# A state-space layer ahead of attention: the first norm moved into the last chunks, PSUM repacked, the second swap moved behind the first product

### What is the reference?

```python
dtA = A * dt[:, None]                       # H=128 channels, N=64 states, complex
Cc = Bc[None, :, :] * (x[..., 0] + 1j * x[..., 1]) * (jnp.exp(dtA) - 1.0) / A
V = jnp.exp(dtA[:, :, None] * ell)          # ell = 0..1023
h = 2.0 * jnp.einsum('chn,hnl->chl', Cc, V).real          # (16, 128, 1024)
h = h + attention(layernorm(h), w_qkv, b_qkv, w_out, b_out)   # 32 heads, causal, ALiBi
h = h + ffn(layernorm(h), gate_w, base_w, base_b, lora_A, lora_B)
# layernorm: (x - mean) / sqrt(var + 1e-05) over the 1024 features
```

### What does the change do?

The product for the second half's swap moves behind chunk 0's products, and both swaps use PSUM banks 0 and 1. A chunk's result is packed into half of one bank (bank 3 or 2, alternating) where it was spread over two, so that the norm's mean, variance and reciprocals have banks 1 and 3. Half 0's mean is formed after chunk 4, its variance after chunk 6 and thus ahead of the last chunk; centring, squares, the table load for the square root and the root move up in the lists of VectorE and ScalarE. VectorE multiplies chunk 0 ahead of its work for the second swap. The rounding of weight units 0 and 1 moves from the last chunks to places around the first swap's copy.

```diff
-    mean_at, var_at, nwt, rec = ([banks[:, bank + 2 * h, n * P:(n + 1) * P] for h in range(2)] for bank, n in ((4, 0), (5, 0), (5, 1), (5, 2)))
+    LN_BANK, OUT_BANK = (1, 3), (3, 2)
+    mean_at, var_at, nwt, rec = ([banks[:, bank, n * P:(n + 1) * P] for bank in LN_BANK] for n in range(4))
...
+    def out_at(k):
+        return banks[:, OUT_BANK[k % 2], 0:SC * CB * NA // 2]
...
         add_turns(1)
+        dve.wait_ge(decayed, 1)
+        multiply(0)
         decay_e(1)
-        dve.wait_ge(decayed, 1)
         for k in range(NCH):
-            multiply(k)
+            if k:
+                multiply(k)
             if k + AHEAD < NCH:
                 add_turns(k + AHEAD)
-        mean_off(0)
+            if k == NCH // 2 + 1:
+                mean_off(0)
         scale(0)
...
             nc.scalar.copy(channels(E2, h).rearrange("p (q a) s -> p q a s", q=2),
-                           banks[:, 2 * h:2 * h + 2, :].rearrange("p q (a s) -> p q a s", s=HS)).then_inc(e2_ready, 1)
+                           banks[:, 0:2, :].rearrange("p q (a s) -> p q a s", s=HS)).then_inc(e2_ready, 1)
...
-            got = banks[:, 2 * (k % 2):2 * (k % 2) + 2, :].rearrange("p b (q x) -> p (b q) x", x=P)
+            got = out_at(k).rearrange("p (q x) -> p q x", x=CB * NA)
...
         sines(0)
         squares(0)
+        weight_high(nc, act, M, S, 0)
         e_swapped(0)
+        weight_high(nc, act, M, S, 1)
         sines(1)
-        e_swapped(1)
         for k in range(NCH):
             if k + 1 < NCH:
                 squares(k + 1)
+            if k == NCH - 2:
+                square(0)
             if k:
                 leave(k - 1)
+            if k == 1:
+                e_swapped(1)
             if k + AHEAD < NCH:
                 sines(k + AHEAD)
-            if k >= NCH - 2:
-                weight_high(nc, act, M, S, k - (NCH - 2))
-        square(0)
-        nc.scalar.activation(M.spare[:, :], M.phase[:, 0:1], ACT.Sqrt)
+            if k == NCH - AHEAD - 1:
+                nc.scalar.activation(M.spare[:, :], M.phase[:, 0:1], ACT.Sqrt)
+        root(0)
         leave(NCH - 1)
-        root(0)
         weight_high(nc, act, M, S, 2)
...
-        for h in range(2):
+        def swap_halves(h):
             pe.wait_ge(e1_ready, h + 1)
+            if h:
+                pe.wait_ge(e2_ready, h)
             for q in range(2):
-                ins = nc.tensor.matmul(banks[:, 2 * h + q, :], M.swap[:, :],
+                ins = nc.tensor.matmul(banks[:, q, :], M.swap[:, :],
                                        channels(E1, h)[:, q * NA // 2:(q + 1) * NA // 2, :], start=True, stop=True)
             ins.then_inc(swapped, 1)
...
+        swap_halves(0)
         for k in range(NCH):
             pe.wait_ge(v_ready, k + 1)
             pe.wait_ge(parts, k + 1)
-            if k == 1:
-                pe.wait_ge(e2_ready, 2)
...
+                at = out_at(k)[:, q * CB * NA:(q + 1) * CB * NA]
...
-                        ins = nc.tensor.matmul(banks[e * NB:(e + 1) * NB, 2 * (k % 2) + q // 4, (q % 4) * P:(q % 4) * P + CB * NA],
+                        ins = nc.tensor.matmul(at[e * NB:(e + 1) * NB, :],
...
             ins.then_inc(filled, 1)
-            if k == NCH - 3:
-                pe.wait_ge(summed, NCH)
+            if k == 0:
+                swap_halves(1)
+            if k == NCH // 2:
                 pe.wait_ge(freed, NCH // 2)
                 average(M.H, 0, mean_at, averaged)
-        pe.wait_ge(squared, 1)
-        average(M.sq, 0, var_at, varied)
+            if k == NCH - 2:
+                pe.wait_ge(squared, 1)
+                average(M.sq, 0, var_at, varied)
...
-                    ins = nc.tensor.transpose(banks[:, 2 + 2 * c + d // 4, d % 4 * P:(d % 4 + 1) * P], M.H[:, d, c, :], M.ident[:, :])
+                    ins = nc.tensor.transpose(banks[:, 4 + 2 * c + d // 4, d % 4 * P:(d % 4 + 1) * P], M.H[:, d, c, :], M.ident[:, :])
...
-            nc.scalar.copy(M.h2[:, q // 2, q % 2 * OH:(q % 2 + 1) * OH], banks[:, 2 + q, :]).then_inc(M.h_turned, 1)
+            nc.scalar.copy(M.h2[:, q // 2, q % 2 * OH:(q % 2 + 1) * OH], banks[:, 4 + q, :]).then_inc(M.h_turned, 1)
```

More of the change, by code:

```diff
@@ L562, in leave @@
             act.wait_ge(filled, k + 1)
-            got = banks[:, 2 * (k % 2):2 * (k % 2) + 2, :].rearrange("p b (q x) -> p (b q) x", x=P)
+            got = out_at(k).rearrange("p (q x) -> p q x", x=CB * NA)
             for odd_s in range(2):
                 for odd_a in range(2):
-                    src = got[odd_s * NB:(odd_s + 1) * NB, :, 0:CB * NA]\
+                    src = got[odd_s * NB:(odd_s + 1) * NB, :, :]\
                         .rearrange("p q (c a e) -> p q c a e", c=CB, e=2)[:, :, :, :, odd_a]
@@ L626, in _, with average @@
             nc.tensor.matmul(banks[:, 3, :], M.mean_w[:, :], spread(M.mean_w[:, :], 1, 4), start=True, stop=True)
-        for h in range(2):
+        def swap_halves(h):
             pe.wait_ge(e1_ready, h + 1)
+            if h:
+                pe.wait_ge(e2_ready, h)
             for q in range(2):
-                ins = nc.tensor.matmul(banks[:, 2 * h + q, :], M.swap[:, :],
+                ins = nc.tensor.matmul(banks[:, q, :], M.swap[:, :],
                                        channels(E1, h)[:, q * NA // 2:(q + 1) * NA // 2, :], start=True, stop=True)
             ins.then_inc(swapped, 1)
-        def average(source, h, out_at, done):
+        def average(source, h, into, done):
             for d in range(DK):
-                ins = nc.tensor.matmul(out_at[h], M.mean_w[:, :], source[:, d, :, h * HS:(h + 1) * HS],
+                ins = nc.tensor.matmul(into[h], M.mean_w[:, :], source[:, d, :, h * HS:(h + 1) * HS],
                                        start=(d == 0), stop=(d == DK - 1))
             ins.then_inc(done, 1)
+        swap_halves(0)
         for k in range(NCH):
```

### Where does the old version spend its time?

One profiled execution on the slowest core, in us unless ns is written; L12 is line 12 of the kernel. 1 busy time (PEld: TensorE's weight loads), 2 busy tenths in 40 slices (PEclk: granted clock), 3 DMA queues, 4 the chain that ended last, 5 costly groups with the idle time before them and its releaser, 6 DMA issues.

```text
span 243.4 us, 4653 instructions; the slowest of 8 cores (235.4 to 243.4 us)
## 1 busy us (share of the span) xinstructions
PE 203.0 (83%) x1711; PEld 174.4 (72%) x1711; DVE 148.8 (61%) x441; ACT 145.3 (60%) x347; POOL 134.5 (55%) x128
## 2 busy tenths in 40 slices
PE   0005838999997499999979889999999999959995
PEld 0002314999997389899869889999987688848895
DVE  4999995765410947801354576767758264998612
ACT  2499942999958617614737697677958804803000
POOL 2000029888288350898970499757798980783000
PEclk9999995755575589999999999999999999988999
DMA  6940004000290000369005969118039207200202
GB/s 154 312 154 0 0 1 171 3 3 4 79 268 0 0 3 0 95 150 269 8 3 176 302 214 307 42 34 312 5 124 289 113 0 259 86 3 0 86 3 86
DMA packets 4630, 25.05 MB, mean 103 GB/s; under 512 B 640, under 2 KB 1024, under 8 KB 2048
## 3 DMA queue, kind: packets, MB, share of 16 engines
q1 hardware_dynamic: 4608, 24.76, 31.7%
HBM read 23.71 MB, written 1.05 MB: 102 GB/s over the span
## 4 chain that ended last, share of the span: by engine, by line
PE 59%; DMA 8%; DVE 8%; ACT 7%; issue 5%; SPq 0%; DVEq 0%; ACTq 0%
PE banks L879 20%; PE banks L652 10%; DMA w_raw<-weights 8%; PE banks L983 7%; PE banks L943 6%; PE banks L636 5%; ACT at_scores L1090 3%; PE banks L907 2%; ACT w_high L158 2%; PE banks L630 2%; PE banks L925 1%; PE banks L898 1%; DVE s_e L458 1%; DVE ff_normed L1262 1%; PE banks L1000 1%
## 5 line engine op out<-in xcount | busy, mean ns | idle before, releaser
L166 POOL TENSOR_TENSOR w_low<-w_raw,w_high 128x512 fp32r<-128x512 f32 x68 | 89.8, 1356 | 48.9 <-ACT w_high L158 48.9
L336 POOL TENSOR_TENSOR s_w<-s_g,s_e 128x256 f32<-128x256 f32 x32 | 24.5, 802 | 35.1 <-DVE s_g L491 32.2
L158 ACT CAST w_high<-w_raw 128x2048 fp32r<-128x2048 f32 x20 | 37.8, 1906 | 6.5 <-DMA w_raw<-weights 6.4
L879 PE MATMUL banks<-x_high,w_low 128*128 128x256 f32 x128 | 33.0, 294 | 0.0
L879 PE MATMUL banks<-x_high,w_high 128*128 128x256 f32 x128 | 31.5, 282 | 0.0
L652 PEld LDWEIGHTS banks<-s_w,s_v 128*64 128x64 f32 x512 | 28.8, 205 | 1.7 <-issue 1.7
L652 PE MATMUL banks<-s_w,s_v 128*64 128x32 f32 x512 | 29.1, 293 | 0.0
L1090 ACT ACTIVATE at_scores<-at_scores,at_minima 128x128 f32<-128x128 f32 x64 | 24.9, 391 | 3.6 <-DVE at_minima L1187 3.6
L626 PE MATMUL banks<-mean_w 128*128 128x512 f32 x14 | 8.6, 780 | 21.0 <-DVE s_e L434 21.0
L879 PEld LDWEIGHTS banks<-x_high,w_low 128*128 128x128 f32 x128 | 24.3, 190 | 1.4 <-issue 1.2
L879 PEld LDWEIGHTS banks<-x_high,w_high 128*128 128x128 f32 x128 | 24.4, 191 | 0.1
(11 more groups left out here) (200 smaller groups left out, 438.4 us busy)
## 6 DMA issues: line engine op xcount, KB each, us to landing
w_raw<-weights SPq DMA_DIRECT2D x20, 1024.0 KB, 8.7
out<-ff_result SPq DMA_DIRECT2D x3, 256.0 KB, 2.1
ff_lora_a_gate<-la_gate SPq DMA_DIRECT2D x1, 544.0 KB, 11.5
at_out_b<-out_b SPq DMA_DIRECT2D x1, 512.0 KB, 4.7
ff_base_b<-base_b SPq DMA_DIRECT2D x1, 512.0 KB, 6.0
ff_lora_b<-lora_bt SPq DMA_DIRECT2D x1, 512.0 KB, 12.3
s_pack<-pack SPq DMA_DIRECT2D x1, 448.0 KB, 5.1
out<-ff_result SPq DMA_DIRECT2D x2, 128.0 KB, 1.7
```

What stands on the lines that cost most here:

```text
L158: nc.scalar.copy(M.high[k][:, :], M.raw[k][:, :]).then_inc(S.w_high, 1)
L166: ins = nc.gpsimd.tensor_tensor(out=M.low[k][:, piece], in0=M.raw[k][:, piece], in1=M.high[k][:, piece].bitcast(F32), op=ALU.subtract)
L336: ins = ptt(out=w[k % NW][:, :, c, :], in0=spread(G[:, c, chunk(k)], 2, NA), in1=E[:, :, chunk(k)].rearrange("p a s -> p s a"), op=ALU.mult)
L879: ins = nc.tensor.matmul(*operands, start=(m == 0), stop=(m == ALL3 - 1))
```

### How long did it take before?

| What | Before |
|---|---|
| Median of 3 runs | 245.38 us (245.37 to 245.79) |
| The profiled execution's own time | 245.09 us |
| Span of the profiled core (core 1, the slowest) | 243.4 us |
| Spans of the eight cores | 235.4 to 243.4 us |
| Mean granted TensorE clock of the cores | 0.900 to 0.964 |
| PE busy | 203.0 us (83%) |
| VectorE busy | 148.8 us (61%) |
| ScalarE busy | 145.3 us (60%) |
| GpSimd busy | 134.5 us (55%) |

### What happened to the run time?

Change in run time: -1.6%.

The changed kernel takes 240.82 us (median of 4 runs, 240.32 to 241.08) against 245.38 us before; the ratio is 0.9844, with a 95% interval of 0.9801 to 0.9887. The profiled execution took 240.81 us, and its slowest core, core 3, spans 239.1 us (243.4 before, on core 1). Busy times hardly moved: TensorE 202.8 us, VectorE 147.6, ScalarE 144.6, GpSimd 135.5. The work is the same; its waits are not.

The account below looks back on a forecast made before the run. TensorE was taken to set the pace where the change acts: 4.7 us of waits saved, 0.6 us lost at the front, 4.1 us less, plus 0.3 us from the clock. Forecast 241.0 us, range 239.2 to 242.9.

Parts of the forecast that it names:

- term of 4.7 us for the two pauses: TensorE around the first variance: the change removes the 1.03 us wait before it and the 3.65 us idle after it.
- one chunk of 3.6 us covers the chain of root, reciprocal and scaling: End of the chunks: root, reciprocal and scaling run under the last chunk, 3.6 us, about the 3.65 us wait.
- the loss at the front: TensorE's first work becomes chunk 0, needing GpSimd's first four products at 38.15 us; second swap began at 37.5; 0.6 us lost.
- 4.1: Sum up to the first projection: 4.1 us less, starting near 78.3 us instead of 82.4, with everything later moving along.
- the clock: First projection matmuls: TensorE runs into them without a pause, so a higher clock may add a gain of 0.3 us.
- The way to a slower kernel that was named: Chunks: ScalarE, not TensorE, paces them, 3.8 + 2.4 us come in, time about 247 us; slower given 0.04.

### Why was the prediction right in its sum, and where its terms were off?

The forecast was 241.0 us (239.2 to 242.9), 4.4 us less than before; 240.82 us were measured. The direction and the main mechanism hold, but two terms were mis-sized, and together with a gain that isn't the change's they nearly cancel. That the sum came out within 0.2 us is in part luck.

**The main cause is shown: the first norm's variance, root and scaling now run under the last chunk.** Before, TensorE stood 3.65 us between the variance and the first projection, waiting for root, reciprocal and scaling. With only the variance and the root put back behind the last chunk, and every other part of the change kept, that pause is back (3.64 us) and the kernel takes 245.69 us, ratio 1.001 to the kernel before (0.9984 to 1.0037). The prediction's term of 4.7 us for the two pauses (1.03 us ahead of the variance, 3.65 behind it) is right: the changed kernel has neither. The claim that one chunk of 3.6 us covers the chain of root, reciprocal and scaling held, but with next to nothing to spare: on seven of the eight cores the first projection starts 0.10 or 0.11 us after the scaled x_high is there, and the hand-over took the same 0.10 us in the kernel before, where TensorE stood waiting for it.

**The step that failed: the loss at the front.** The prediction said that chunk 0, now TensorE's first work behind the first swap, waits for GpSimd's first four products until 34.91 + 9.71 / 3 = 38.15 us, and that this costs 0.6 us. On the profiled core (core 3) chunk 0 began at 39.92 us and chunk 1 at 46.39; before, on core 1, chunk 1 began 21.66 / 6 = 3.6 us after chunk 0's start at 41.24, at 44.85: 1.5 us lost (1.2 in the mean of the eight cores, 45.45 us for 44.26). Two things were missing. A third of twelve products isn't the time of the first four, for one of these took 1.75 us where the three others took 0.76 or 0.77, so the four took 3.92 us; the trace before has the same slow product among its first four. And GpSimd also needs ScalarE's copy of the first swap. On four cores, the profiled one among them, that swap took 3.4 to 3.7 us, most of it at a granted clock of 0.50; there GpSimd waited for the copy, began at 35.5 to 36.3 us, and chunk 0 began at 39.6 to 40.4. On the other four the swap took 1.98 us at a clock of 1.00; GpSimd began at 34.3 to 34.8 us, released by VectorE, and chunk 0 began at 38.3 to 38.8. On the profiled core, 4.68 - 1.54 = 3.1 us, less 0.35 us by which mainly the chunk products ran longer there, give the 2.79 us by which the first projection really came earlier, not 4.1 (3.1 in the mean of the cores).

**Mis-sized the other way: the clock.** It was put at 0.3 us. The stretch from the first projection to the first scores fell from 34.20 to 33.47 us, 0.7 us (0.6 in the mean of the cores): the first eight products took 3.60 us instead of 3.75, and the mean behind them 1.95 instead of 2.53. Another 0.66 us on the slowest core come from the last stretch, the feed-forward. There the core profiled before was an outlier (37.15 us; 35.4 to 35.6 on its seven neighbours), and in the mean of the cores this stretch didn't get shorter. So this isn't a part of the change, and it brought the forecast nearer than its terms were.

**The way to a slower kernel that was named didn't come.** ScalarE was to pace the chunks because the second swap's copy, the table load and the squares stand in its list. That copy waited 1.17 us, but the four chunks behind it took 14.46 us, 3.6 each as before.

**What the prediction didn't see: one part of the change loses what another gains.** It treated the swap's new place as a fixed cost of 0.6 us. With the second swap put back ahead of chunk 0 and all else kept, the kernel took 238.94 us, ratio 0.9741 (0.9700 to 0.9783) to before, about 2.5 us less than the changed kernel by the two ratios. Ahead of chunk 0 most of the swap runs in time in which TensorE has nothing else, for it waits for VectorE and GpSimd there whatever the order: with the swap first, chunk 0 begins 1.0 us later (40.27 us for 39.30, means of the cores), but chunk 1 1.6 us earlier (43.88 for 45.45). The products from the first mean to the first projection also ran 1.0 us shorter without a pause, at a higher clock: the first mean took 2.82 us for 3.65, with 1.00 granted on four cores where the changed kernel had 0.50 on all eight. That the swap's place raised the clock isn't shown.

**The casts.** The prediction gave their move no term. With the casts of the first two weight units back in the last chunks, the root is late and TensorE pauses 0.61 us (mean of eight cores) ahead of the projection; that kernel took 242.28 us (ratio 0.9876, 0.9845 to 0.9907), and the mean span of its cores is 237.7 us for 236.2. The early casts are thus a condition for the norm fitting under the last chunk; how the rest of the 1.5 us arises is open.

**The packed banks** leave the durations much as they were: ScalarE's copies of a chunk's result took 386 ns each (389 before), a chunk 3.6 us in both. That they are needed for the new order was not tried.

### What carries over to other kernels?

When a short chain over other engines stands between two pieces of TensorE's work, look for independent work of the same length to run over it; undoing that one placement tells whether it was the gain. Work moved to another place must be priced by what its engine does in the hole it leaves: a product that runs while its engine waits for someone else costs little, and behind "useful" work that was put first it lengthens the path. Waits of another engine are room for extra work only up to the slack of the chain behind them, here at most 0.05 us.

### What did the runs show of the hardware?

The chunk products take the same time at both clock levels. Before the change, core 2 ran them at a granted clock of 1.00 (2.4 GHz) from about 45 us on, and core 1 at 0.50 (1.2 GHz) from 50 us on. The six chunks on core 2, on core 1, and the stretch from 50 to 55 us on core 2 and on core 1, in which TensorE had 94 and 95 of them under way:

```profile
39.75 21.90 PE L652 MATMUL banks<-s_w,s_v 128*64 128x32 f32 x384 [0.40 <-POOL s_w L336]
```

```profile
41.24 21.66 PE L652 MATMUL banks<-s_w,s_v 128*64 128x32 f32 x384
```

```profile
50.00:55.00 5.00, 5.00 (x94) 5.00 (x92) 2.36 (x2) 4.85 (x8) 4.66 (x7) 1.00 0.02 3
```

```profile
50.00:55.00 5.00, 5.00 (x95) 5.00 (x94) 3.59 (x4) 4.83 (x10) 4.39 (x7) 0.50 0.01 3
```

In this stretch the clock matters for what stands between the chunks: the mean right behind them took 2.05 us on core 2 and 3.79 us on core 1, still at 1.00 and 0.50.

In the changed kernel, GpSimd's one slow product on core 3 (1.75 us for 0.76, from 37.31 us) overlaps in time with VectorE's product of E1 with its decay for the second half (from 36.85 us), which took 1.59 us there and 1.22 for the first half, when GpSimd was idle. In the Trainium skill, the page "SBUF — State Buffer", section "Who interferes with whom", says that a VectorE instruction with two inputs in SBUF contends with a GpSimd instruction that reads SBUF. Both are of that kind, and the trace agrees: here both ran longer, and on cores 1, 4, 5 and 7, where VectorE's product began 0.06 or 0.07 us ahead of a GpSimd product, VectorE's took 1.21 or 1.22 us and GpSimd's 1.77. No run kept the two apart.
